# Recurrence of a fused block: the high weights applied to each half of the state by itself, sums formed in PSUM

## What was changed

SPAN = B is the distance between column groups. The high weights are applied to the two halves in two matmuls that add into the same 8 columns, put_share adds its own two halves there in the same way, VectorE's three additions a step go, and ScalarE reads the banks that TensorE filled. The state buffer is cleared once at the start.

```diff
-        hs = s.sb("hs", [P, 4, KD, 2 * B], F16)
+        hs = s.sb("hs", [P, 4, KD, 2 * SPAN], F16)
...
-        pre_f, pre_gi, pre_o = f_ps[:, 64:64 + 2 * B], gi_ps[:, 64:64 + 4 * B], o_ps[:, 64:64 + 2 * B]
+        def sums(bank, n):
+            return bank[:, 0:n * SPAN].rearrange("p (g b) -> p g b", b=SPAN)[:, :, 0:B]
+        pre_f, pre_gi, pre_o = sums(f_ps, 2), sums(gi_ps, 4), sums(o_ps, 2)
...
             def low_products(bank, slot, g0, g1):
                 for g in range(g0, g1):
                     for k in range(KD):
-                        pe.matmul(bank[:, (g - g0) * 2 * B:(g - g0) * 2 * B + B], whl[:, k, g * P:(g + 1) * P],
+                        pe.matmul(bank[:, (g - g0) * SPAN:(g - g0) * SPAN + B], whl[:, k, g * P:(g + 1) * P],
                                   hs[:, slot, k, 0:B], start=False, stop=False, skip_group_check=True)
             def high_products(bank, slot, g0, g1):
                 for g in range(g0, g1):
                     for k in range(KD):
-                        mm = pe.matmul(bank[:, (g - g0) * 2 * B:(g - g0 + 1) * 2 * B], whh[:, k, g * P:(g + 1) * P],
-                                       hs[:, slot, k, :], start=False, stop=True, skip_group_check=True)
+                        for half in range(2):
+                            mm = pe.matmul(bank[:, (g - g0) * SPAN:(g - g0) * SPAN + B], whh[:, k, g * P:(g + 1) * P],
+                                           hs[:, slot, k, half * SPAN:half * SPAN + B], start=False, stop=True,
+                                           skip_group_check=True)
                 return mm
             def put_share(T, slot, bank, a, z, done):
                 pe.wait_ge(done, T + 1)
-                pe.matmul(bank[:, 0:(z - a) * 2 * B], ident16[:, :],
-                          now[:, slot, a:z, :].rearrange("p g n -> p (g n)"), start=True, stop=False,
-                          skip_group_check=True)
+                for half in range(2):
+                    pe.matmul(sums(bank, z - a), ident16[:, :], now[:, slot, a:z, half * B:(half + 1) * B],
+                              start=(half == 0), stop=False, skip_group_check=True)
...
-                    act.wait_ge(f_added, T + 1)
-                    act.activation(f[:, p, :], pre_f, ACT.Sigmoid,
+                    act.wait_ge(f_full, T + 1)
+                    act.activation(halves(f[:, p, :]), pre_f, ACT.Sigmoid,
                                    scale=1.0 / UP).then_inc(f_done, 1)
...
-                    for bank, n, pre, full, added in ((f_ps, 2, pre_f, f_full, f_added),
-                                                      (gi_ps, 4, pre_gi, gi_full, gi_added),
-                                                      (o_ps, 2, pre_o, o_full, o_added)):
-                        dve.wait_ge(full, T + 1)
-                        dve.tensor_reduce(pre.rearrange("p (g b) -> p g b", b=B),
-                                          bank[:, 0:n * 2 * B].rearrange("p (g s b) -> p g b s", g=n, s=2),
-                                          AX.X, ALU.add).then_inc(added, 1)
```

More of the change, by code:

```diff
@@ L1020 @@
 UP = 16.0
-MADE = 9
+SPAN = B
+MADE = 10
 class RecurrenceAhead:
@@ L1097, in recurrence @@
         f_full, gi_full, o_full = s.sem("f_full"), s.sem("gi_full"), s.sem("o_full")
-        f_added, gi_added, o_added = s.sem("f_added"), s.sem("gi_added"), s.sem("o_added")
         f_done, gi_done, o_done = s.sem("f_done"), s.sem("gi_done"), s.sem("o_done")
@@ L1102, in recurrence, with halves @@
         xs_hi_done, xs_done = s.sem("xs_hi_done"), s.sem("xs_done")
-        pre_f, pre_gi, pre_o = f_ps[:, 64:64 + 2 * B], gi_ps[:, 64:64 + 4 * B], o_ps[:, 64:64 + 2 * B]
+        def sums(bank, n):
+            return bank[:, 0:n * SPAN].rearrange("p (g b) -> p g b", b=SPAN)[:, :, 0:B]
+        pre_f, pre_gi, pre_o = sums(f_ps, 2), sums(gi_ps, 4), sums(o_ps, 2)
+        def halves(a):
+            return a.rearrange("p (k n) -> p k n", k=KD)
         share_full, share_done, now_hi_done, now_hi_seen, now_done = (
@@ L1310, in body @@
                     T, p = TB * j + SUB * q + i, i % 2
-                    act.wait_ge(f_added, T + 1)
-                    act.activation(f[:, p, :], pre_f, ACT.Sigmoid,
+                    act.wait_ge(f_full, T + 1)
+                    act.activation(halves(f[:, p, :]), pre_f, ACT.Sigmoid,
                                    scale=1.0 / UP).then_inc(f_done, 1)
-                    act.wait_ge(gi_added, T + 1)
-                    act.activation(gi[:, p, :], pre_gi, ACT.Sigmoid,
+                    act.wait_ge(gi_full, T + 1)
+                    act.activation(gi[:, p, :].rearrange("p (g b) -> p g b", b=B), pre_gi, ACT.Sigmoid,
                                    scale=1.0 / UP).then_inc(gi_done, 1)
-                    act.wait_ge(o_added, T + 1)
-                    act.activation(o[:, p, :], pre_o, ACT.Sigmoid,
+                    act.wait_ge(o_full, T + 1)
+                    act.activation(halves(o[:, p, :]), pre_o, ACT.Sigmoid,
                                    scale=1.0 / UP).then_inc(o_done, 1)
@@ L1396, in body @@
                     pool.tensor_copy(dst.rearrange("p (s k b) t -> p s k (b t)", s=2, k=KD),
-                                     hs[:, (i + 1) % 4, :, :].rearrange("p k (s b) -> p s k b", s=2)
+                                     hs[:, (i + 1) % 4, :, :].rearrange("p k (s b) -> p s k b", s=2)[:, :, :, 0:B]
                                      ).then_inc(hist_done, 1)
@@ L1496, in side @@
                                              op1=ALU.add).then_inc(acc_step, 1)
-            def halves(a):
-                return a.rearrange("p (k n) -> p k n", k=KD)
             def body(j, q, routing, sharing):
@@ L1523, in body @@
                     dve.wait_ge(h_ready, T + 1)
-                    dve.tensor_tensor(hs[:, nxt, :, B:2 * B], halves(h[:, p, :]), hs[:, nxt, :, 0:B],
+                    dve.tensor_tensor(hs[:, nxt, :, SPAN:SPAN + B], halves(h[:, p, :]), hs[:, nxt, :, 0:B],
                                       ALU.subtract).then_inc(lo_ready, 1)
@@ L1530, in _ @@
             then(dve.memset(factor[:, :], UP))
+            then(dve.memset(hs[:, :, :, :], 0.0))
             then(dve.memset(cell[:, 1, :], 0.0))
@@ L1539, in _ @@
             dve.wait_ge(hi_ready, 1)
-            dve.tensor_tensor(hs[:, 0, :, B:2 * B], h0[:, :, :], hs[:, 0, :, 0:B], ALU.subtract).then_inc(lo_ready, 1)
+            dve.tensor_tensor(hs[:, 0, :, SPAN:SPAN + B], h0[:, :, :], hs[:, 0, :, 0:B], ALU.subtract).then_inc(lo_ready, 1)
             blocks(dve, body, start=lambda j: low_x1(j + 1))
```

## The computation

```python
xW = jnp.einsum('ntd,dg->ntg', x, Wx) + b         # x (8, 512, 256), Wx (256, 1024)
def step(carry, xw_t):
    prev_h, prev_c = carry                         # (8, 256) each
    a = xw_t + prev_h @ Wh                         # Wh (256, 1024)
    i, f, o = (jax.nn.sigmoid(a[:, n * 256:(n + 1) * 256]) for n in range(3))
    g = jnp.tanh(a[:, 768:])
    next_c = f * prev_c + i * g
    next_h = o * jnp.tanh(next_c)
    return (next_h, next_c), next_h
```

## Baseline

| What | Value |
|---|---|
| Time, median of 3 runs | 2991.34 us (2987.54 to 2991.47) |
| The profiled execution: its span | 2987.9 us |
| TensorE matmuls: busy, instructions | 2687.0 us (90%), 27862 |
| VectorE: busy, instructions | 2090.5 us (70%), 7424 |
| ScalarE: busy, instructions | 1402.4 us (47%), 4046 |
| GpSimd: busy, instructions | 715.5 us (24%), 1892 |
| Additions of halves (L1509), mean of one over 2000 to 2880 us | f 198 ns, gi 231 ns, o 199 ns |
| High products (L1171), mean of one there | 172 ns, overlapping |

### One profiled run, no edit

How to read it: one execution, slowest core, us unless ns; L and a number is a source line. 1 busy time by engine, 2 the same in 40 slices (tenths; PEclk the granted TensorE clock), 3 DMA queues, 4 the chain that set the end, 5 groups by cost and what they waited for, 6 DMA issues and landing times. The chain is left out here.

```text
span 2987.9 us, 83757 instructions
## 1 busy us (share of the span) xinstructions
PE 2687.0 (90%) x27862; PEld 2086.6 (70%) x27862; DVE 2090.5 (70%) x7424; ACT 1402.4 (47%) x4046; POOL 715.5 (24%) x1892
## 2 busy tenths in 40 slices
PE   3999999899999999999999765788888888888887
PEld 2788888678888888888898544555555555555553
DVE  7666666566667666766767467777777777777776
ACT  2554555455555555555555533334343334333331
POOL 2000000012222222222222144333333333333331
PEclk7999999999999999999999855666666666666557
DMA  4333333265456544655555300000000000000000
GB/s 145 124 127 120 110 115 120 74 229 183 164 163 196 184 161 159 202 176 161 184 182 175 104 1 0 3 4 4 4 4 4 4 4 4 4 4 4 5 4 9
DMA packets 128869, 270.41 MB, mean 91 GB/s; under 512 B 17754, under 2 KB 46682, under 8 KB 122426
## 3 DMA queue, kind: packets, MB, share of 16 engines
q1 hardware_dynamic: 125756, 254.86, 26.3%
q0 software_dynamic: 1152, 8.39, 0.7%
q10 hardware_dynamic: 1888, 6.30, 0.6%
HBM read 173.03 MB, written 96.47 MB: 90 GB/s over the span
## 5 line engine op out<-in xcount | busy, mean ns | idle before, releaser
L889 POOL TENSOR_TENSOR prob<-prob,rinv 128x512 f32<-128x512 f32 x256 | 259.7, 1041 | 826.2 <-DVE rinv L935 824.5
L1312 ACT ACTIVATE forget<-f_ps 128x16 f32<-128x16 f32 x512 | 94.2, 184 | 561.4 <-DVE f_ps L1509 561.2
L1396 POOL COPY hist<-hs 128x32 f16 x512 | 167.7, 328 | 703.6 <-DVE hs L1524 703.6
L1164 PE MATMUL f_ps<-hs,whl 128*128 128x8 f16 x2048 | 136.1, 172 | 168.5 <-DVE hs L1520 166.7
L825 ACT ACTIVATE prob<-prob,nmax 128x512 f32<-128x512 f32 x256 | 184.4, 721 | 164.4 <-DVE nmax L927 164.2
L1164 PEld LDWEIGHTS f_ps<-hs,whl 128*128 128x128 f16 x2048 | 94.4, 105 | 202.3 <-DVE hs L1520 201.4
L1233 PE MATMUL ffn_ps<-weh,hist 128*128 128x512 f16 x512 | 220.0, 531 | 0.0
L942 DVE COPY dist<-dist_ps 128x320 f32<-128x320 f32 x256 | 124.9, 488 | 120.6 <-PE dist_ps L645 120.6
L1321 ACT ACTIVATE tc<-cell 128x16 f32<-128x16 f32 x512 | 110.4, 216 | 182.6 <-DVE cell L1518 182.6
L1520 DVE TENSOR_TENSOR hs<-out_gate,tc 128x16 f16<-128x16 f32 x512 | 90.6, 177 | 144.1 <-ACT tc L1321 144.1
L1385 POOL TENSOR_TENSOR now<-share,now 128x64 f16<-128x64 f16 (+1 forms) x515 | 160.2, 311 | 93.7 <-POOL now L1382 93.7
(11 more groups left out here) (233 smaller groups left out, 8257.1 us busy)
## 6 DMA issues: line engine op xcount, KB each, us to landing
skew<-dist SPq DMA_DIRECT2D x256, 320.0 KB, 2.8
prob<-skew SPq DMA_DIRECT2D x256, 256.0 KB, 2.8
raw<-in_w_dram SPq DMA_DIRECT2D x48, 1024.0 KB, 5.2
part<-context SPq DMA_DIRECT2D x34, 1024.0 KB, 5.3
context<-split POOLq DMA_DIRECT2D x8, 1024.0 KB, 4.9
x_raw<-in_xT_dram SPq DMA_DIRECT2D x8, 512.0 KB, 5.7
x<-in_xT_dram ACTq DMA_DIRECT2D x4, 1024.0 KB, 9.5
raw_w<-in_wqkvo_dram SPq DMA_DIRECT2D x4, 1024.0 KB, 6.7
```

The lines of the kernel that those rows point to most:

```text
L889: pool.tensor_tensor(prob[:, i, :], prob[:, i, :], rinv[:, i:i + 1].to_broadcast([P, L]), ALU.mult).then_inc(prob_done, 1)
L1164: pe.matmul(bank[:, (g - g0) * 2 * B:(g - g0) * 2 * B + B], whl[:, k, g * P:(g + 1) * P], hs[:, slot, k, 0:B], start=False, stop=False, sk ...
L1396: pool.tensor_copy(dst.rearrange("p (s k b) t -> p s k (b t)", s=2, k=KD), hs[:, (i + 1) % 4, :, :].rearrange("p k (s b) -> p s k b", s=2) ...
```

## Timing with the edit

The edit cost 10.6% of the run time.

The changed kernel takes 3306.72 us (median of 4 runs, 3305.91 to 3316.82) against 2990.02 us before: 316.7 us more, a ratio of 1.106 with a 95% interval of 1.104 to 1.108. The profiled execution has a span of 3305.0 us.

The account below looks back on a forecast made before the run. The gate chain and TensorE's program order compete in each recurrence step; 2.5 us plus 0.5 us per 16 steps gives 84 us over 28 routed groups, the four others some 4 us less: about +80 us, 3072 us, range 3015 to 3135.

Parts of the forecast that it names:

- The clock: Recurrence, TensorE: denser work holds the high clock level somewhat longer, leaving 5 to 6 low-level slice steps in 16.
- TensorE's extra 0.5 us: Each recurrence step: sixteen more high products and three more put_shares, absorbed by idle time at high clock, fully showing at low.
- The gate chain: Products, sigmoids, cell, tanh, next state in each step: +0.33 us for matmuls, about -0.22 us for the addition, net near +0.1 us.
- The cost of a matmul: Recurrence, TensorE's high products: 27 ns each, so 19 more matmuls take 0.5 us a step.

## Afterwards

### Why the prediction was wrong

The forecast was slower, 3072 us with a range of 3015 to 3135 us. It was slower, but by 317 us and not by 80. The kernel lost 10.6% because twice as many high products cost TensorE two things beyond their own time: the clock's high level, and a loop body that stays loaded.

- **The clock.** The prediction said that the denser TensorE would hold the high level somewhat longer, leaving 5 to 6 steps in 16 in which TensorE's extra 0.5 us shows. This step failed. The granted clock was 0.50 in the stretch from 2000 to 2600 us, where it had been 0.67, although TensorE's matmuls were busy for the same time (525 against 528 us). So all 13 steps with a slice pay: with three slice matmuls such a step took 2.72 us where it had taken 2.24 us, against 2.27 us for a step that the chain of sigmoids and cell bounds. With the high products padded by zeros to 32 columns, in the same number and order, the clock was 0.82, the same step took 2.73 us at the low level and 2.23 us at the high level, and the kernel took 3151.4 us (one run), 155 us less. With the loop's body halved, which removes the code loading, the clock without padding stayed at 0.50, and the same padding gave 107 us (3243.5 to 3136.3 us). The padded clock is above that of the kernel before, so these figures are what the high level gives back, and more than the fall from 0.67 to 0.50 cost.
- **Code loading.** The prediction had no term for it. A routed pass of TensorE's loop grew from 608 to 912 matmuls, each with its weight load. The changed kernel moved 303 packets of instructions against 33, nine for a pass, and TensorE stood still for 147 us in waits with no visible cause against 1.5 us. The kernel before, with only its loop body doubled and no other work, moved 202 packets and lost 47 us (3037.8 us). With the changed kernel's body halved the gaps went, and it took 3243.5 us (one run). That rearrangement costs 96.8 us by itself, measured on the kernel before (3086.8 us with its body halved); if it costs the changed kernel as much, code loading was worth 160 us with narrow products (3306.7 to 3243.5 us, plus 96.8) and 112 us with wide ones (3151.4 to 3136.3 us, plus 96.8). The 96.8 us are probably too much, as on the kernel before the rearrangement also took the clock from 0.67 to 0.59, which it did in neither changed kernel. With the 73 us of waits that the rearranged loop shows in each of them, code loading comes to 136 and 88 us. The Trainium skill, "Runtime: NRT & Kernel Launch", section "Instruction fetch mechanics", says that instructions come in blocks of 16 KiB and that a taken branch whose target lies outside the current two blocks forces a fetch before execution goes on. The trace agrees on the size of a packet, about 16 KB, and the longest gap of the pass that was followed, 3.27 us, stands at the turn of the loop. On what stays loaded the measurement differs: the kernel before had 608 matmuls and 608 weight loads in a pass, by the page's 256 instructions a block nearly five blocks (an estimate), and moved one packet in 800 us. The same section gives TensorE room for 2048 instructions; there the measurement differs too, as a pass of 912 matmuls and 912 weight loads, 1824 instructions before the others, was loaded again each time.
- **What adds up.** Read from the steps alone, 13 steps with 0.48 us more are 6.2 us in a group of 16, and the gaps are 5.4 us. Together that estimate is 11.6 us, and the measured difference is 11.3 us (37.3 to 48.6 us a group). By the runs, the change with wide products and no code loading costs 49.5 us over the kernel before with the same halved body. With 155 us for the clock and 112 us for code loading that makes the 317 us; in the other order it is 49.5, 107 and 160 us. These sums close by construction, since they are differences of the same runs, and they rest on the price of the rearrangement. With 73 us as its price, what is left besides the two causes is 73 us instead of 49.5. So the clock has a span of 107 to 155 us, code loading one of 88 to 160 us and the rest one of 49.5 to 73 us. That rest, at a clock as high as the prediction assumed or higher, is what its 80 us should be compared with.
- **The gate chain.** The prediction said: 12 more matmuls ahead of the candidate's sigmoid, +0.33 us, less 0.22 us for the addition, so near +0.1 us. This held and came out smaller. From the first low product to the start of the cell's addition the kernel before took 1.51 to 1.56 us in most steps and the changed kernel 1.58 us (2505.30 to 2506.88). The addition was worth more than forecast: the prediction let 0.1 us between the products' end and the sigmoid stay, and 0.03 us stayed. With the additions left out, and with them the low half of the state, and no matmul added, the same stretch took 1.28 us and the kernel 2899.0 us. So the gain side was real, 91 us, and the matmuls took it back.
- **The cost of a matmul.** 27 ns each, at 16 columns and at 8: it held, and 19 of them are 0.5 us a step. The direction came from here and was right; the size was missed by the two terms above.

What stays open: how few matmuls in the loop's body would have let it stay loaded (a pass of 608 stays; those of 912, and of 876 in the block without routing, where 28 packets were moved from 1750 to 1900 us, do not), whether less padding would raise the clock as much, and what exactly the rearranged loop costs the changed kernel.

### What to carry to other kernels

Splitting a small matmul into two does not halve its cost: at 16 columns and at 8 it took the same 27 ns, so TensorE's time for it doubled. The matmuls' busy share did not tell the clock: it was 88% in both kernels here, with a clock of 0.67 in one and 0.50 in the other. Before code in a loop grows, compare the body's length with one that is known to stay loaded, and look at the instruction queue's packets and at waits on "issue" at the loop's turn. Removing three VectorE additions a step from the chain was worth 3% here, and 19 more matmuls a step on TensorE cost more than that.

### What the runs showed of the hardware

- With 24 of 32 columns of each high product zero, and the order of the matmuls kept, the granted clock rose from 0.50 to 0.82. The products' spacing did not grow: 16 of them took 0.43 us at 8 columns (2503.09 to 2503.52 us), and at 32 columns 0.43 us at the low level (2499.95 to 2500.38 us) and 0.40 us at the high level (2507.93 to 2508.33 us).
- A loop body of 608 matmuls with their weight loads ran without an instruction packet for each pass (one in 800 us, 33 in the whole run), one of 912 took nine in each. A body of 1216 took 202 packets in the run. Its gaps add up to about 4.4 us a pass (70 us in 16 passes), those of the body of 912 to about 4.6 us (147 us in 32): the gaps did not grow with the body.
- The profile can name a wrong releaser for such a gap: 3.64 us at the loop's turn were put down to GpSimd in the kernel before with a long body, where the operation named works three steps ahead and ended 0.5 us before TensorE went on.
